# A masked attention layer over an 8192 x 8192 adjacency: the second half of the last row block loaded in pieces of 512 columns

### Which function is being tuned?

```python
h = x @ W                                   # 8192 x 64
f1, f2 = h @ a[:64, 0], h @ a[64:, 0]
e = leaky_relu(f1[:, None] + f2[None, :], 0.01)
e = where(adj > 0, e, -1e12)
y = x + elu(softmax(e, axis=1) @ h)
out = (y - mean(y)) / sqrt(var(y) + 1e-5)   # over the 64 features
```

### What was edited?

The last row block was loaded as seven whole chunks and two halves of the last chunk. Now chunks 0 to 3 are whole and chunks 4 to 7 are halves of 512 columns each. Each piece is still two transfers, and each half has semaphores of its own; the wait of TensorE follows `pieces`. There are 12 pieces where 9 were, and as each is two transfers, six more transfers are issued.

```diff
-        alone_loaded = [[sem(f"alone_loaded{c}{half}") for half in range(2)] for c in range(2 * CH + 3)]
+        alone_loaded = [[sem(f"alone_loaded{c}{half}") for half in range(2)] for c in range(2 + CH + CH // 2 + CH)]
...
         def pieces(s):
 
             if s == S - 1:
-                return [(D * c, D) for c in range(CH - 1)] + [(ND - D, D // 2), (ND - D // 2, D // 2)]
+                return [(D * c, D) for c in range(CH // 2)] + [(ND // 2 + D // 2 * i, D // 2) for i in range(CH)]
...
         def landing(s, d0, half):
 
             if s == S - 1:
-                return alone_loaded[2 + CH + d0 // D + (d0 % D > 0)][half], 16
+                return alone_loaded[2 + CH + d0 // D + max(d0 - ND // 2 + D // 2, 0) // D][half], 16
```

### What did one profiled run look like?

How to read it: one execution, slowest core, us unless ns; L and a number is a source line. 1 busy time by engine, 2 the same in 40 slices (tenths; PEclk the granted TensorE clock), 3 DMA queues, 4 the chain that set the end, 5 groups by cost and what they waited for, 6 DMA issues and landing times.

```text
span 680.8 us, 23324 instructions
## 1 busy us (share of the span) xinstructions
PE 618.9 (91%) x10472; PEld 613.1 (90%) x10472; DVE 545.6 (80%) x954; ACT 571.4 (84%) x597; POOL 251.4 (37%) x334
## 2 busy tenths in 40 slices
PE   5789988999989998999899999899999999999890
PEld 5689988999989998999899999899999999989890
DVE  4698777888858896788878898688987889788886
ACT  3699885999759995999869998599969999699941
POOL 4299941620242229712225202542135234511030
PEclk9899999999989999999899999999999999999996
DMA  9999999999999999999999999999999999999920
GB/s 172 108 108 109 109 109 108 108 109 108 119 109 108 109 109 119 108 109 110 109 118 108 109 109 116 111 109 109 108 117 108 107 107 113 112 107 107 95 34 18
DMA packets 49015, 72.87 MB, mean 107 GB/s; under 512 B 1808, under 2 KB 25360, under 8 KB 48912
## 3 DMA queue, kind: packets, MB, share of 16 engines
q0 software_dynamic: 44352, 67.11, 99.9%
q10 hardware_dynamic: 3248, 2.92, 1.5%
q1 hardware_dynamic: 1312, 1.31, 0.6%
HBM read 270.57 MB, written 2.10 MB: 401 GB/s over the span
## 4 chain that ended last, share of the span: by engine, by line
PE 71%; POOL 9%; DMA 8%; DVE 4%; ACT 3%; another core or an unknown queue 3%; issue 2%; ACTq 0%; DVEq 0%
PE acc L927 53%; PE turned L911 13%; DMA marks<-in_adj_dram 7%; POOL parts L270 2%; ACT signs L538 2%; POOL parts L266 2%; POOL sums L265 2%; PE acc L864 2%; PE acc L892 1%; PE acc L885 1%; DMA w_in<-in_L_gnn_W_dram 1%; POOL tree L420 1%; POOL tree L429 1%; POOL marks L388 1%
## 5 line engine op out<-in xcount | busy, mean ns | idle before, releaser
L538 ACT ACTIVATE signs<-f1row,f2huge 128x1024 fp8e4<-128x1024 f32 x512 | 541.4, 1147 | 15.4 <-DVE edges L672 12.1
L927 PE MATMUL acc<-parts,edges 128*128 128x130 f16 x8192 | 511.0, 221 | 6.4 <-DVE edges L672 3.3
L927 PEld LDWEIGHTS acc<-parts,edges 128*128 128x128 fp8e5 x8192 | 478.3, 98 | 8.0 <-DVE f1row L613 4.6
L672 DVE TENSOR_TENSOR edges<-turned,signs 128x512 int32<-128x512 int32 x256 | 176.8, 691 | 103.4 <-PE turned L911 94.5
L911 PE MATMUL turned<-ident,marks 128*128 128x128 bf16 x2048 | 156.4, 219 | 30.5 <-DMA marks<-in_adj_dram 28.2
L699 DVE TENSOR_TENSOR seen<-turned,seen 128x512 int32<-128x512 int32 x256 | 174.3, 681 | 0.0
L678 DVE TENSOR_TENSOR edges<-turned,edges 128x512 int32<-128x512 int32 x256 | 174.3, 681 | 0.0
L911 PEld LDWEIGHTS turned<-ident,marks 128*128 128x128 bf16 x2048 | 125.6, 98 | 34.0 <-DVE edges L678 17.6
L388 POOL DMA_DIRECT2D marks<-in_adj_dram x84 | 64.4, 770 | 240.8 <-PE turned L911 234.3
L503 ACT COPY raw<-acc 128x390 f32<-128x390 f32 (+1 forms) x48 | 18.4, 456 | 62.1 <-PE acc L927 61.3
L321 POOL TENSOR_TENSOR tiny<-tiny 128x8 f32<-128x8 f32 x21 | 4.2, 200 | 55.0 <-DVE tiny L316 53.9
(11 more groups left out here) (116 smaller groups left out, 197.1 us busy)
## 6 DMA issues: line engine op xcount, KB each, us to landing
marks<-in_adj_dram POOLq DMA_DIRECT2D x46, 1024.0 KB, 53.3
marks<-in_adj_dram POOLq DMA_DIRECT2D x34, 512.0 KB, 60.7
out_dram<-dev ACTq DMA_DIRECT2D x7, 256.0 KB, 10.1
x_all<-in_x_dram SPq DMA_DIRECT2D x1, 1024.0 KB, 5.7
x_all<-in_x_dram ACTq DMA_DIRECT2D x1, 1024.0 KB, 6.8
marks<-in_adj_dram POOLq DMA_DIRECT2D x4, 256.0 KB, 69.4
out_dram<-dev SPq DMA_DIRECT2D x1, 256.0 KB, 2.5
w_in<-in_L_gnn_W_dram ACTq DMA_DIRECT2D x2, 16.0 KB, 4.8
```

The lines of the kernel that those rows point to most:

```text
L538: nc.scalar.activation(signs8[:, d % 4, :, c], f1row[:, side], ACT.Relu, bias=f2huge[:, 2 * d + c:2 * d + c + 1], scale=HUGE, saturate=Fal ...
L672: nc.vector.tensor_tensor(pos32[:, d % 4], turned32[:, d % 2], signs32[:, d % 4], ALU.bitwise_and) \
L927: last = nc.tensor.matmul(at(kind, k), made[:, d % 4, P * k:P * k + P, c], parts[:, t, kind], start=(d == 0 and c == 0 and k == k0), stop= ...
```

### How long did it take before?

| what | value |
| --- | --- |
| time, median of three runs | 682.22 us (682.13 to 682.32) |
| the profiled execution | 682.59 us |
| its span in the trace | 680.8 us |
| TensorE matmuls busy | 618.9 us, 91% |
| ScalarE busy | 571.4 us, 84% |
| VectorE busy | 545.6 us, 80% |
| adj transfers | 67.11 MB written, 99.9% of 16 DMA engines |
| chain that ended last | TensorE 71%, GpSimd 9%, DMA 8% |

### What happened to the run time?

The kernel needs nearly the same time, 0.22% less.

The changed kernel takes 680.67 us (median of 13 runs, 680.50 to 681.19), the kernel before 682.19 us (median of 13 runs). The ratio is 0.9978, with a 95% interval of 0.997 to 0.9985, so the change saves 1.5 us, between 1.0 and 2.0. The span of the profiled execution falls from 680.8 to 678.8 us.

The account below looks back on a forecast made before the run. TensorE was taken to pace the last row block, stopped only by waits for adj: 3.0 us of waits removed less 0.5 us given back by later last landings saves 2.5 us, giving 679.7 us, range 678.5 to 681.4 us.

Parts of the forecast that it names:

- VectorE and ScalarE keep up with TensorE: Last row block, per double: TensorE 2.26 us, VectorE three operations of about 0.6 us, ScalarE two of 1.1 us.
- Three waits of 3.0 us on the chain: TensorE idles 0.82, 1.61 and 0.58 us for adj before chunks 4, 5 and 6, all on the chain setting the end.
- First halves come about 5 us earlier, early enough: Chunks land about 10 us apart, so first halves should land about 5 us earlier, more than any of the three waits.
- The last piece of `adj` delays the end by 0.5 us: Short packets and the moved store delay the last landings to about 653.5 to 654, giving back about 0.5 us.
- Short packets cost 3%: Rows of 512 columns lower the DMA rate from 107 to 104 GB/s, about 0.9 us over three chunks of 10 us.
- The store of the previous row block takes some of a microsecond: The store issued at 651.20 moves ahead into the adj stream and may take some of a microsecond more.
- The way to a slower kernel: Short packets cost 15%, three chunks lose 4.5 us, last piece near 657.5, about 683.1 us; chance of slower 0.05.

### Why was the prediction right in its mechanism and too large in its size?

**The main cause.** TensorE sets the pace in the last row block and stood still three times for `adj`, before chunks 4, 5 and 6 (a chunk is 1024 columns, a double a quarter of it; the row block has chunks 0 to 7 and doubles 0 to 31). With these chunks in halves the three waits are gone, and double 24 starts 3.5 us earlier. But then `adj` itself sets the end: TensorE waits 1.22 us for the very last piece (the second half of chunk 7), which lands at 654.5 instead of 653.1, and double 30 starts 2.06 us earlier than before, not 3.4. By medians the kernel is 1.5 us faster (682.19 to 680.67 us); the two profiled executions lie 2.0 us apart. That the last piece binds, and not the sum of the waits, was shown by putting chunk 4 back alone: its wait of 0.74 us came back, the wait at the end disappeared, and the kernel took 680.34 us, no more than with the whole change.

**VectorE and ScalarE keep up with TensorE: right, with one length misread.** A double takes TensorE 2.26 us. The three operations of VectorE take 0.69, 0.68 and 0.68 us, not about 0.6, which makes 2.05 us, and ScalarE ran 30 activations in 31.3 us, 2.1 us for the two of a double. Neither held TensorE up between doubles 16 and 31 of the changed kernel.

**Three waits of 3.0 us on the chain: right, a little too small.** They are gone in the trace. Each also carried a slower start of the transposes (0.61 instead of 0.45 us in the chain), so the true sum was 3.5 us. Of it 0.1 us was lost again at double 28, whose half chunk came just in time (it starts at 648.64, 2.37 us behind the double before it), and 1.4 us at double 30.

**First halves come about 5 us earlier, early enough: right.** The first halves of chunks 4 and 5 land near 617.8 and 627.5, the whole chunks at 622.2 and 633.1 before, 4.4 and 5.6 us later, and no double from 16 to 27 waits.

**The last piece of `adj` delays the end by 0.5 us: the step that failed.** It was to land at 653.5 to 654 and give back 0.5 us; it landed at 654.5 and gave back 1.38 us. Two things were mis-sized. The last piece of the kernel before was taken to land near 652 to 653; it landed at 653.1, and TensorE without a wait would have started on it at 653.16, so there was no room at all, and every delay of `adj` counted in full. And the delay was 1.4 us where 0.9 us was put down for the packets. The 0.9 us was counted over the three chunks with short rows, and there only 0.5 us had built up (chunk 6 landed at 643.3 instead of 642.8). The other 0.9 us came behind them, in the last chunk, for which the prediction had no term for the packets at all, as its rows did not change.

**Short packets cost 3%: the rate was right, the delay was not.** From 610 to 620 the rate fell from 107 to 104 GB/s, the 3% forecast, while the DMA share rose from 1.12 to 1.23. But the last landing moved by 1.4 us in about 30. With the store of the previous row block held back until `adj` was in, the changed pieces landed at 654.1 and the old ones at 652.7, again 1.4 us apart. With as many transfers as the change but rows of full length the last piece landed at 652.7 and the share stayed at 1.12. So the delay goes with the shorter rows, not with the number of transfers; how it comes about, with most of it behind the short rows, is not shown. The Trainium skill, "DMA: Bandwidth & Descriptors", section "Why small descriptors are slow (HBM only)", puts a fixed overhead of about 3 cycles on each packet, beside one cycle for 32 bytes. An estimate from that page is 35 cycles for 1024 bytes and 2 x 19 = 38 for two packets of 512, 9% more, if the bytes written count, and 131 against 2 x 67 = 134 cycles, 2% more, if it is the four times as many bytes read. In these traces the DMA share grew by 10% (1.12 to 1.23) and the rate fell by 3%, so they do not settle which of the two holds.

**The store of the previous row block takes some of a microsecond: not confirmed.** With the store held back the last piece landed 0.4 us earlier, but chunk 0 was 0.4 us early in the same execution, and for the times, 680.39 and 680.67 us, the intervals overlap.

**The way to a slower kernel**, short packets that cost 15%, did not come about. Its mechanism, a last piece so late that the gain is gone, was seen when all eight chunks were cut in halves: the kernel then took 682.15 us, ratio 1.0007 to before. The last piece landed at 657.7 in the profiled execution, of which about 1.9 us were lost before the last row block began. More waits were removed, and by the medians all of the gain was lost.

### What carries over to other kernels?

Before splitting a transfer to start sooner, find when the last piece of the stream lands and when its consumer would want it with all waits gone: the gain ends there, whatever the sum of the waits is. Split only the pieces whose wait survives that test, and no more, since shorter rows slow the very stream that now sets the end: with chunks 5 and 6 in halves and 4 whole the kernel took 680.34 us, no more than the 680.67 us with chunk 4 in halves too. If more transfers are needed, cut between rows rather than within them where the consumer allows it. And before a trace is used to explain a loss, compare it with another one ahead of the place that was changed: part of the difference may already be there.

### What did the runs show of the hardware?

Rows of 512 instead of 1024 bytes written (2 KB instead of 4 KB read) raised the busy share of the DMA engines from 1.12 to 1.24 and lowered their rate from 107 to 104 GB/s, while the same bytes in twice the transfers with rows of 1024 bytes left both as they were. The cost at the last landing was 0.5 us for two more chunks in halves (653.1 to 653.6) and 1.4 us for three. For seven it was 4.6 us in the one profiled execution, or 2.7 us without the 1.9 us by which `adj` was late before that row block. That is 0.25, 0.47 and 0.39 us a chunk; as kernels with the same rows land up to 0.4 us apart (652.7 and 653.1), these numbers cannot say whether the cost grows in proportion.

The stream does not end at once. From 645 to 650 the kernel before still moves 55 GB/s at a share of 0.63, about half of the rate before it, and the last piece lands at 653.1:

```profile
645.00:650.00 5.00, 5.00 (x93) 5.00 (x90) 4.78 (x11) 4.88 (x5) 2.71 (x13) 1.00 0.63 55
```

All of `adj` had been issued since 583.2, so this suggests that some of the 16 engines are done well before the others and that a landing waits for the last of them; the views show only the mean of the 16.
